# The low half of the first batch's late features, made by GpSimd instead of VectorE

### What does this kernel compute?

```python
def _L3_gnn_ref(x, adj, others_weight, self_weight, att_weight):
    b, n, _ = x.shape
    f_out = others_weight.shape[1]
    h = x @ others_weight
    a1 = att_weight[:f_out, 0]
    a2 = att_weight[f_out:, 0]
    u1 = h @ a1
    u2 = h @ a2
    idx1, idx2 = _pair_indices(n)
    e = u1[:, idx1] + u2[:, idx2]
    e = jnp.where(e >= 0, e, ALPHA * e)
    att = jnp.where(adj > 0, e, NEG_BIG)
    att = jax.nn.softmax(att, axis=1)
    out = jnp.einsum('bik,bkl->bil', att, h)
    out = out + x @ self_weight
    return out
...
    h = jnp.maximum(_layernorm(x, axis=-1), 0.0)
    x = x + _L3_gnn_ref(h, adj, L3_gnn_others_weight, L3_gnn_self_weight, L3_gnn_att_weight)
    return x
```

### Which lines change?

The step `late_low` of batch 0 leaves the list of VectorE and is put at the end of the list of GpSimd. It is the same subtraction of 128 x 512 elements, float32 minus float16 into float16. The semaphore `p_g2lo` becomes two, one for each batch, since two engines now raise it. Nothing else in the lists is moved.

```diff
 ORDER = {
     "pool": """
-        adj_low0 adj_low1 layer_weights gat_low.0 gat_low.1 l2_self.0 l2_self.1""".split(),
+        adj_low0 adj_low1 layer_weights gat_low.0 gat_low.1 l2_self.0 l2_self.1 late_low.0""".split(),
...
     "dve": """
...
-        late_feats.0 pair_sum2_b.1 pair_share.1 pair_recip_b.1 pair_scale_b.1 late_feats.1 late_low.0
-        l3_out_a.0 late_low.1 l3_out_b.0 l3_out_a.1 l3_out_b.1""".split(),
+        pair_recip_b.1 pair_scale_b.1 late_feats.1 l3_out_a.0 late_low.1 l3_out_b.0 l3_out_a.1 l3_out_b.1""".split(),
...
-            p_lv p_vcol p_lw p_g p_negmax p_late p_exp p_gs p_g2 p_g2hi p_g2lo p_out
+            p_lv p_vcol p_lw p_g p_negmax p_late p_exp p_gs p_g2 p_g2hi p_g2lo0 p_g2lo1 p_out
...
+                elif name == "late_low":
+                    pool.wait_ge(S["p_g2hi"], q + 1)
+                    pool.tensor_tensor(p_g2hl[:, q, 1], p_g2[:, q], p_g2hl[:, q, 0], ALU.subtract).then_inc(
+                        S["p_g2lo0"], 1)
...
                 elif name == "late_low":
                     dve.wait_ge(S["p_g2hi"], q + 1)
                     dve.tensor_tensor(p_g2hl[:, q, 1], p_g2[:, q], p_g2hl[:, q, 0], ALU.subtract).then_inc(
-                        S["p_g2lo"], 1)
+                        S["p_g2lo1"], 1)
...
                 elif name in ("l3_late", "l3_late_low"):
                     part = 0 if name == "l3_late" else 1
-                    pe.wait_ge(S["p_g2lo" if part else "p_g2hi"], q + 1)
+                    pe.wait_ge(S[f"p_g2lo{q}"] if part else S["p_g2hi"], 1 if part else q + 1)
```

More of the change, by code:

```diff
@@ L44 @@
     "pool": """
-        adj_low0 adj_low1 layer_weights gat_low.0 gat_low.1 l2_self.0 l2_self.1""".split(),
+        adj_low0 adj_low1 layer_weights gat_low.0 gat_low.1 l2_self.0 l2_self.1 late_low.0""".split(),
     "act": """
-        s_root.0 s_root.1 x_apply.0 x_apply.1 x_turn.0 counts x_turn.1 project.0 scores.0 adj_high0
-        adj_high1 exp.0 scores.1 project.1 exp.1 degrees deg_row heads_root.0 edge_exp gat_out.0
-        recip_row heads_root.1 gin.0 root_row gat_out.1 f_root.0 gin.1 edge_high mlp_apply.0 att_0
@@ L50 @@
[L50 to L54, removed]
@@ L55 @@
-        pair_exp_a.1 pair_exp_b.1 late_high.0 late_high.1""".split(),
-    "dve": """
[L57 to L76, removed]
-        late_feats.0 pair_sum2_b.1 pair_share.1 pair_recip_b.1 pair_scale_b.1 late_feats.1 late_low.0
-        l3_out_a.0 late_low.1 l3_out_b.0 l3_out_a.1 l3_out_b.1""".split(),
@@ new lines @@
+        s_root.0 s_root.1 x_apply.0 x_apply.1 x_turn.0 counts x_turn.1 project.0 scores.0 adj_high0 adj_high1
+        exp.0 scores.1 project.1 exp.1 degrees deg_row heads_root.0 edge_exp gat_out.0 recip_row heads_root.1
+        gin.0 root_row gat_out.1 f_root.0 gin.1 edge_high mlp_apply.0 att_0 mlp_turn.0 f_root.1 att_1
+        mlp_apply.1 att_2 m_root.0 mlp_turn.1 att_3 l1_apply.0 l1_high.0 att_own m_root.1 off.0 l1_apply.1
+        l1_high.1 n_root.0 off.1 l2_apply.0 l2_high.0 l2_turn.0 u_high.0 n_root.1 l2_apply.1 l2_high.1
@@ new lines @@
+        l2_scale_a.0 l2_scale_b.0 l2_turn.1 u_high.1 p_root.0 l3_apply.0 l2_scale_a.1 l2_scale_b.1 l3_turn.0
+        p_root.1 pair_rows_a.0 l3_apply.1 pair_rows_b.0 pair_cols.0 l3_turn.1 pair_exp_a.0 pair_rows_a.1
+        pair_rows_b.1 pair_cols.1 pair_exp_b.0 pair_exp_a.1 pair_exp_b.1 late_high.0 late_high.1""".split(),
+    "dve": """
+        x_stats.0 x_join.0 x_stats.1 own_share x_join.1 s_root.0 own_eye x_shift.0 s_root.1 x_apply.0 x_shift.1
+        x_apply.1 score_weights own_eye_low edges biases score_src.0 bias_low gat_mask count16 scores.0
+        row_starts negmax.0 row_ends pick negmax2.0 pick_ends scores.1 score_src.1 weigh.0 degree_sums negmax.1
+        late_0 pair_weights degree_recip negmax2.1 recip.0 late_1 edge_args late_2 edge_max late_4 recip2.0
+        edge_max2 heads_stats.0 weigh.1 heads_join.0 edge_negmax heads_var.0 heads_gain.0 heads_root.0 recip.1
+        heads_shift.0 degrees late_rows degree_roots recip2.1 edge_sum root_high edge_sum2 root_low
+        heads_stats.1 column_counts heads_join.1 heads_var.1 heads_gain.1 heads_root.1 edge_recip heads_shift.1
+        late_share ordinal cap edge_recip2 number mlp_stats.0 one_hot mlp_join.0 edge_scale f_root.0 late_w_high
+        late_none mlp_shift.0 late_w_low late_diag edge_low column_none mlp_stats.1 mlp_join.1 f_root.1
+        mlp_shift.1 mlp_out.0 l1_stats.0 l1_join.0 att_2 m_root.0 l1_shift.0 att_3 l1_apply.0 att_own mlp_out.1
+        l1_low.0 l1_stats.1 l1_join.1 own.0 m_root.1 l1_shift.1 l1_apply.1 l1_out.0 l2_stats.0 l1_low.1
+        l2_join.0 own.1 n_root.0 l2_shift.0 l2_apply.0 late_mask l1_out.1 l2_low.0 lap.0 l2_stats.1 l2_join.1
+        u_low.0 n_root.1 l2_shift.1 l2_apply.1 l2_low.1 lap.1 l2_out_a.0 l2_out_b.0 pair_masks l3_stats_a.0
+        l3_stats_b.0 l3_join.0 u_low.1 p_root.0 l3_shift.0 l3_apply.0 l2_out_a.1 l3_stats_a.1 l2_out_b.1
+        l3_stats_b.1 l3_join.1 p_root.1 l3_shift.1 l3_apply.1 pair_mask_a.0 pair_late2.0 pair_max_a.0
+        pair_negmax_a.0 pair_mask_b.0 pair_max_b.0 pair_negmax_b.0 pair_sum_a.0 pair_sum2_a.0 pair_recip_a.0
+        pair_mask_a.1 pair_late2.1 pair_scale_a.0 pair_max_a.1 pair_sum_b.0 pair_negmax_a.1 pair_mask_b.1
+        pair_share.0 pair_sum2_b.0 pair_max_b.1 pair_sum_a.1 pair_recip_b.0 pair_negmax_b.1 pair_sum2_a.1
+        pair_scale_b.0 pair_recip_a.1 pair_sum_b.1 pair_scale_a.1 late_feats.0 pair_sum2_b.1 pair_share.1
+        pair_recip_b.1 pair_scale_b.1 late_feats.1 l3_out_a.0 late_low.1 l3_out_b.0 l3_out_a.1 l3_out_b.1""".split(),
@@ L79 @@
     "pe": """
         warm_up score_weights fill_0 x_turn.0 fill_1 x_turn.1 score_cols.0 score_rows.0 project.0 fill_2
[L81 to L88, removed]
+        fill_late_0 fill_3 edge_starts project.1 score_rows.1 fill_late_1 score_cols.1 fill_late_2 fill_late_3
@@ new lines @@
+        pair_weights weigh.0 degrees heads.0 weigh.1 deg_row heads.1 recip_row gin.0 root_row picked mlp_in.0
+        gin.1 edge_turn mlp_base.0 mlp_in.1 att_0 mlp_turn.0 att_1 mlp_out.0 att_2 mlp_base.1 mlp_turn.1 att_3
+        mlp_out.1 l1_turn.0 own_spread off.0 l1_base.0 l1_out.0 l1_turn.1 off.1 l1_base.1 l1_out.1 l2_turn.0
+        lap.0 u_base.0 u.0 l2_base.0 l2_out.0 l2_turn.1 lap.1 u_base.1 u.1 l2_base.1 l2_out.1 l3_turn.0
+        pair_cols.0 pair_rows.0 pair_feats.0 l3_turn.1 l3_self.0 pair_rows.1 pair_cols.1 pair_feats.1 l3_self.1
@@ L89 @@
+        l3_early_a.0 l3_early_b.0 l3_early_a.1 l3_late.0 l3_early_b.1 l3_late_low.0 l3_late.1 l3_late_low.1""".split(),
 }
```

### What did one profiled run look like?

How to read it: one execution, slowest core, us unless ns; L and a number is a source line. 1 busy time by engine, 2 the same in 40 slices (tenths; PEclk the granted TensorE clock), 3 DMA queues, 4 the chain that set the end, 5 groups by cost and what they waited for, 6 DMA issues and landing times.

```text
span 103.4 us, 2321 instructions; the slowest of 8 cores (102.0 to 103.4 us)
## 1 busy us (share of the span) xinstructions
PE 94.2 (91%) x793; PEld 72.1 (70%) x793; DVE 81.5 (79%) x379; ACT 62.2 (60%) x163; POOL 15.3 (15%) x29
## 2 busy tenths in 40 slices
PE   3999679999989999998999999999999979899960
PEld 1347358699989867675756583959958967788950
DVE  1478599989799999997599959937626967989970
ACT  3149769999928738187997462813560473689400
POOL 7600000699000040400000000050031000000000
PEclk9999999999999999999999999999999999999999
DMA  2997985000000000000000000000000000000023
GB/s 61 257 138 171 286 287 208 0 0 3 0 6 0 0 0 3 0 6 0 0 0 0 0 6 0 0 0 0 3 6 0 0 0 0 0 0 0 6 98 105
DMA packets 2180, 4.27 MB, mean 41 GB/s; under 512 B 373, under 2 KB 1146, under 8 KB 2042
## 3 DMA queue, kind: packets, MB, share of 16 engines
q1 hardware_dynamic: 1882, 3.94, 13.9%
q10 hardware_dynamic: 288, 0.20, 0.9%
HBM read 3.61 MB, written 0.52 MB: 40 GB/s over the span
## 4 chain that ended last, share of the span: by engine, by line
PE 48%; DVE 26%; DMA 9%; ACT 9%; issue 3%; SPq 2%
PE bank L1220 9%; DMA adj_n<-adj_rows 9%; PE bank L1285 4%; PE bank L1237 4%; PE bank L1361 3%; PE bank L1409 3%; PE bank L1084 3%; PE bank L1226 3%; PE bank L1227 3%; ACT att_t L419 2%; DVE g_y L913 2%; PE bank L1242 2%; DVE g_pt L889 2%; PE bank L1278 2%; ACT s_t L532 2%
## 5 line engine op out<-in xcount | busy, mean ns | idle before, releaser
L1084 PE MATMUL bank<-ones 128*128 128x512 f16 x33 | 10.3, 459 | 1.6 <-POOL eps_col L313 1.6
L1084 PEld LDWEIGHTS bank<-ones 128*128 128x128 f16 x33 | 3.7, 118 | 6.4 <-issue 3.6
L1285 PE MATMUL bank<-s_h,g_pt 128*128 128x128 f32 x64 | 7.6, 276 | 0.0
L364 POOL TENSOR_TENSOR s_t<-s_e,deg_row 128x512 f32<-128x512 f32 x2 | 2.7, 1352 | 32.6 <-ACT s_e L502 32.6
L1285 PEld LDWEIGHTS bank<-s_h,g_pt 128*128 128x128 f32 x64 | 7.3, 192 | 0.0
L1220 PEld LDWEIGHTS bank<-w,s_e 128*128 128x128 f32 x48 | 6.1, 191 | 1.2 <-issue 0.5
L1220 PE MATMUL bank<-w,s_e 128*128 128x128 f32 x48 | 6.6, 281 | 0.1
L342 POOL TENSOR_TENSOR adj_hl<-adj_t,adj_hl 128x1024 f16<-128x1024 f32 x2 | 4.3, 2186 | 14.8 <-ACT adj_hl L393 14.8
L1226 PE MATMUL bank<-adj_hl,s_e 128*128 128x512 f16 x16 | 6.1, 379 | 0.0
L1227 PE MATMUL bank<-adj_hl,s_e 128*128 128x512 f16 x16 | 6.1, 379 | 0.0
L474 ACT ACTIVATE s_e<-s_e,s_s 128x512 f32<-128x512 f32 x8 | 5.7, 710 | 0.2 <-DVE s_s L883 0.2
(11 more groups left out here) (308 smaller groups left out, 271.8 us busy)
## 6 DMA issues: line engine op xcount, KB each, us to landing
adj_n<-adj_rows SPq DMA_DIRECT2D x4, 256.0 KB, 8.9
adj_t<-adj_cols SPq DMA_DIRECT2D x1, 1024.0 KB, 11.2
w<-weights SPq DMA_DIRECT2D x1, 576.0 KB, 12.2
x_all<-x SPq DMA_DIRECT2D x2, 256.0 KB, 3.7
out<-x_all SPq DMA_DIRECT2D x4, 128.0 KB, 1.9
w<-weights ACTq DMA_DIRECT2D x1, 192.0 KB, 4.5
rows<-vectors SPq DMA_DIRECT2D x1, 192.0 KB, 9.5
cols<-columns ACTq DMA_DIRECT2D x1, 4.0 KB, 3.2
```

The lines of the kernel that those rows point to most:

```text
L1084: pe.matmul(b[:], ones16[:], ones16[:].unsqueeze(1).broadcast_to([P, T, P]), start=True, stop=True)
L1285: ins = pe.matmul(bank_a[q][:, t * P:(t + 1) * P], g_pt[:, q, j, t * P:(t + 1) * P], s_h1[:, q, j], start=(j == 0), stop=(j == T - 1))
```

### How fast was the old version?

| | before |
|---|---|
| time, median of 3 runs (lowest, highest) | 105.25 us (104.7, 112.25) |
| profiled execution, its own time | 105.27 us |
| its span, slowest core (all: 102.0 to 103.4) | 103.4 us |
| TensorE matmuls busy | 94.2 us, 91% |
| VectorE busy | 81.5 us, 79% |
| ScalarE busy | 62.2 us, 60% |
| GpSimd busy | 15.3 us, 15% |
| chain that ended last, by engine | TensorE 48%, VectorE 26%, DMA 9%, ScalarE 9% |

### What was expected?

The prediction took TensorE to bound the last stage, so the earlier low halves and first store gave nothing and the sum was 0.0 us. It forecast 105.1 us, a little under the median, range 104.4 to 105.8.

### Faster or slower?

New time over old: 1.0096, so slower.

The changed kernel took 106.04 us (median of 4 runs, 105.94 to 106.09). The kernel before took 105.19 us (median of 4 runs). The ratio is 1.0096, with a 95% interval of 1.006 to 1.0131. So the change made the kernel slower: by 0.85 us by the medians, by 1.0 us by the ratio, and by 0.6 to 1.4 us by the interval. In some executions of these kernels one core, at times two, shows a lower granted clock (0.949 to 0.984 of full speed) and the time is 2 to 8 us longer, as in the highest run of before (112.25 us, by its time), and such executions are left out of every ratio.

A forecast was written before the change was run, and what follows sets the result against it.

The forecast's parts named there:

- the low half of batch 1: VectorE, last stage: starts about 0.15 us earlier than 99.05; TensorE comes to it only at 100.01, so gain nothing.
- what GpSimd needs: Batch 0's late low half on GpSimd: 0.05 us signal plus 1.15 us, ending at 98.60, 0.2 before VectorE did.
- TensorE's bound: Last stage, 98.16 to 100.46 without gap: an earlier low half gives nothing, a later costs only past about 98.9 to 99.1.
- the step that failed: Late low half of batch 0: 0.68 us comes off VectorE and the same subtraction goes on GpSimd, which is free.
- The first store: Last stage: VectorE goes straight to the first output addition, so this store leaves about 0.6 us earlier, but isn't the last.
- The rival that was named: Last stage: GpSimd and VectorE slow each other; subtraction 1.44 us, signal 0.4 late, kernel near 105.7 us; no own chance.

### Why was the prediction wrong?

The prediction was 105.1 us in a range of 104.4 to 105.8; the measured time is 106.04 us, outside it. The change of under 2%, to which it gave 0.94, did come, but as a loss and not as the nothing that it was added up to.

**The main cause.** GpSimd's new subtraction reads SBUF at the very time at which VectorE scales the late features of batch 1, an instruction with both tensor inputs in SBUF. VectorE's instruction is held until GpSimd's is over: it took 1.68 us instead of 0.69. With one of its operands in PSUM, which leaves out a division and keeps everything else of the changed kernel, it took 0.69 us and the kernel 105.14 us, a ratio of 1.0009 to the kernel before (0.9975 to 1.0043). With a GpSimd subtraction of other data merely added to the kernel before, the ratio was 1.0095, with 1.68 us again. These two runs show the cause.

**The size.** All times here are of the changed kernel's trace, where the last float32 matmuls end at 98.68 and 24 float16 matmuls follow, 8 of them waiting for the low half of batch 1. The hold costs 1.68 - 0.69 = 0.99 us on VectorE. Without it the low half of batch 1 would be ready at 100.14 - 0.99 = 99.15, and TensorE would come to it at 98.68 + 16 x 0.056 = 99.58, with 1.35 / 24 = 0.056 us for each matmul in a row. So 0.43 us of it is slack, and 0.56 is left. TensorE then starts the last 8 matmuls at 100.20, 0.06 later still, and alone after a wait they take 0.64 us and not 8 x 0.056 = 0.45. The sum is 0.56 + 0.06 + 0.19 = 0.81 us. The last addition starts 2.18 us after the float32 matmuls' end, against 1.37 before, which is the same 0.81 us.

**Right: what GpSimd needs.** The prediction gave GpSimd's subtraction 1.15 us and the signal 0.05 us, an estimate without a row, and said that it would end 0.2 us before VectorE had ended it, and so in time for TensorE. It took 1.16 us, started 0.07 us after the high half (97.05 against 96.35 + 0.63 = 96.98), and ended at 98.21; TensorE loaded its weights at 98.41.

**Right: TensorE's bound.** The prediction held that the end stays while both low halves arrive in time. The kernel with one operand of VectorE's scaling in PSUM bears it out: GpSimd's result is in time there, and the last addition starts at the old distance of 1.37 us.

**Wrong: the step that failed.** The prediction called GpSimd free, put the cost of its work to VectorE at nothing, and went on from there: the low half of batch 1 can start "about 0.15 us earlier", which gives nothing, and the sum is 0.0 us. It took for granted that VectorE's instructions keep their durations beside GpSimd. That cost was 0.99 us, of which 0.81 reached the end. The low half of batch 1 started at 99.45, which is 0.77 us after the float32 matmuls; before it was 99.05 - 99.11 = -0.06. It came 0.83 us later and not 0.15 earlier. The first store, said to leave 0.6 us earlier, left 0.39 us later on the same scale: 99.12 - 98.68 = 0.44 after those matmuls, against 99.16 - 99.11 = 0.05. Where the hold is absent, in the kernel with the operand in PSUM, both steps come out as forecast: the low half of batch 1 started at 98.45 - 98.67 = -0.22, which is 0.16 us earlier, and the first store left at 98.11 - 98.67 = -0.56, which is 0.61 us earlier. So the rest of the working was sound, and the missing hold alone turned it.

**The rival that was named** had both engines slower beside each other and 105.7 us. It was in the right place, but it was sized as a mild slowdown (0.29 us on GpSimd) and a late signal, and VectorE's own share of it had no number. In fact GpSimd's subtraction took 1.16 us, against 1.15 for the same form at 42.12 us of the kernel before, and VectorE's scaling ended 0.55 us after it. With a GpSimd instruction of 2.13 us the same VectorE instruction took 2.65 us, and the kernel 107.01 us.

**What the profile before already held.** The 1.15 us of GpSimd's earlier subtractions were taken as the price of a free engine. But the long VectorE instructions beside them read PSUM, as the one of 0.86 us does. Timeline of the kernel before, rows that the prediction did not use:

```profile
42.37 0.86 DVE L800 BATCH_NORM_STATS2 f_stats<-bank 128x6 f32<-128x128 f32 x4
...
67.84 0.68 DVE L977 SCALAR_TENSOR_TENSOR s_e<-g_pt,s_e 128x512 f16<-128x512 f32 x1
...
77.30 1.26 POOL L364 TENSOR_TENSOR s_t<-s_e,deg_row 128x512 f32<-128x512 f32 x1 [7.64 <-ACT s_e L502]
```

The first ran beside GpSimd's subtraction at 42.12 and reads a bank. The 1.44 us that the prediction took for the length of another form was the same multiplication as the one of 1.26 us at 77.30, with VectorE idle beside it. The long one began at 68.21, while VectorE was 0.37 us into an instruction with two SBUF inputs that ran to 68.52. There VectorE came first, kept its 0.68 us, and GpSimd took 0.18 us longer; on all 8 cores it is 1.44 us against 1.26 or 1.27. So the row that the prediction read as the duration of a form is most likely the mark of a collision. No run took this one apart.

Side by side, VectorE's scaling of batch 1 took 1.68 us with two SBUF inputs beside a GpSimd reader of 1.15 or 1.16 us, 2.65 beside a reader of 2.13, 0.69 with one input in PSUM beside a reader of 1.15, and 0.69 beside a memset of 0.95 us. In the rows of 1.68 and 2.65 us GpSimd had started first, and VectorE's instruction ended 0.54 to 0.55 us after it; at 68.21 us VectorE had started first, and GpSimd's instruction was the longer one.

### What carries over to other kernels?

Before moving work to an idle GpSimd, list the VectorE instructions that will run in its window. Here GpSimd read two SBUF tiles and started first, and the two VectorE instructions with both tensor inputs in SBUF that met it took 1.68 us instead of 0.69 and 1.15 instead of 0.69. So 0.68 us taken off VectorE put 0.99 us back on it. Either place the GpSimd instruction beside VectorE work that reads PSUM (0.69 us here), or count what is left of it when the VectorE instruction starts (1.13 of its 1.16 us here, of which 0.99 were lost) as VectorE time, and compare that with the slack behind the VectorE instruction that is held (here 0.43 us). Then ask what the move can gain at all: with the hold taken away it gained nothing here (ratio 1.0009), since the chain of the kernel before ends in 2.30 us of TensorE work without a gap.

A free engine is not shown by a low busy share: take the same form twice from the trace, with the neighbour idle and with it busy (1.26 and 1.44 us here), and look at what the neighbour read.

### What did the runs show of the hardware?

- The held VectorE instruction ends 0.54 to 0.55 us after GpSimd's, and not a full 0.69: 98.76 against 98.21 in the changed kernel, 98.44 against 97.89 and 100.16 against 99.62 with a short and a long GpSimd subtraction added to the kernel before, and 99.53 against 98.99 for another VectorE instruction when GpSimd's subtraction was started later. So 0.14 to 0.15 us of its 0.69 don't come behind GpSimd's end.
- With a lead of 0.03 us (97.05 against 97.08 in the changed kernel) and of 0.02 us (96.74 against 96.76 and 97.49 against 97.51 with GpSimd's work added) it was VectorE's instruction that became longer, not GpSimd's. What happens when VectorE leads by as little was not tried.
- GpSimd's 128x512 subtraction kept its duration to 0.01 us in the collisions in which it started first: 1.15 and 1.16 us, as in its earlier subtractions of the same form (1.16 at 36.22 and 1.15 at 41.69 in the changed kernel), although VectorE was held.
- With GpSimd's subtraction started later, TensorE waited 0.44 us for it, and the 24 float16 matmuls behind the wait took 1.51 us at a granted clock of 1.000 of full speed, against 1.35 in the kernel before, where they follow others without a gap: 0.16 us more.
